# A four-layer graph network: batch loops written out in a row, indices read in place

### Which function is being tuned?

```python
# layer 0: attention, softmax over the edges of one source
e = leaky(s_src[src] + s_dst[dst]); v = exp(e - max(segment_max(e, src), 0))
out = segment_sum(v / segment_sum(v, src)[src] * (h @ W.T)[dst], src)
# layer 1: attention over the edges of one destination, then
h_neigh = segment_sum(alpha * h_msg[src], dst)
out = leaky(h + h_neigh + (h * h_neigh) @ W2 + b2)
# layer 2: three rounds of
agg = segment_sum(h[src] * (src != dst), dst)
h = relu(concat(agg @ W_conv + b_conv, h) @ W_upd + b_upd)
# layer 3: gated messages with edge features
z = concat(x[dst], x[src], edge_attr)
out = x + segment_sum(sigmoid(z @ W_f + b_f) * softplus(z @ W_s + b_s), dst)
```

### What does the change do?

`steps` becomes a plain Python loop: each of the 220 batches of a stage (and each bucket of the sort, each group of a scatter) is written out as instructions of its own, with constant addresses and constant wait counts, and no hardware loop is left. The block words are loaded ten at a time; the block numbers stay in registers. `gathers` and `scatter` read their indices where they lie, without staging copies and without the lag of one step; a gather waits for its own ring slot's last landing and for its consumption.

```diff
-def steps(eng, count, ring, lag, step, load=None, head=None):
+def steps(eng, count, ring, lag, step, load=None):
+    for s in range(count + lag):
         if load is None:
             step(s, s % ring)
         else:
-            step(s, s % ring, load.words(s, 1)[0] if load.lag <= s < count + load.lag else None)
-    head = head or -(-max(lag, 1) // ring)
-    for s in range(head * ring):
-        peeled(s)
-    if count > head * ring:
-        with eng.Fori(head, count // ring) as i:
-            words = load.words(i * ring, ring) if load else None
-            for r in range(ring):
-                step(i * ring + r, r, *([words[r]] if load else []))
-    for s in range(count, count + lag):
-        peeled(s)
+            step(s, s % ring, load.word(s) if load.lag <= s < count + load.lag else None)
...
-    def words(self, s, n):
-        return self.nc.values_load_multi_w_load_instructions(
-            self.table[0:1, bass.ds(s - self.lag, n)], ...)[1]
+    def word(self, s):
+        b = s - self.lag
+        if b % GROUP == 0:                       # GROUP = 10
+            self.held = self.nc.values_load_multi_w_load_instructions(
+                self.table[0:1, b:b + GROUP], ...)[1]
+        return self.held[b % GROUP]
...
-                    place_pair(0)
-                    with dve.Fori(1, BUCKETS // 2) as i:
+                    for i in range(BUCKETS // 2):
                         place_pair(i)
...
         def scatter(pool, tag, home, table, first=0, count=COLS // SU):
...
-                    pool.tensor_copy(scatter_rec[:, r, :], record[:, bass.ds(...)])
-                    pool.tensor_copy(scatter_slot[:, r, :], v["slot"][:, bass.ds(...)]).then_inc(staged, 1)
...
+                if s >= SR:
+                    pool.wait_ge(sent[r], (s - r) // SR * (16 * SU))
+                for c in range((first + s) * SU, (first + s + 1) * SU):
+                    pool.indirect_dma_start(
+                        out=target, out_offset=bass.IndirectOffsetOnAxis(ap=v["slot"][:, c:c + 1], axis=0),
+                        in_=record[:, c * REC:(c + 1) * REC], in_offset=None).then_inc(sent[r], 16)
+            steps(pool, count, SR, 0, step)
...
-        def gathers(pool, tag, sources, freed, ring=RING):
-                    for table, idx, stage, place, got in sources:
-                        last = pool.tensor_copy(stage[:, r, :], idx[:, bass.ds(s * U, U)])
-                    last.then_inc(staged, 1)
-                if past(s, 1):
-                    q, before = s - 1, (r - 1) % ring
-                    if past(s, ring + 1):
-                        pool.wait_ge(freed, q - (ring - 1))
-                    pool.wait_ge(staged, q + 1)
-                    hold_wait(pool, passed)
...
+        def gathers(pool, sources, freed, ring=RING):
+                if s >= ring:
+                    for table, idx, place, got in sources:
+                        pool.wait_ge(got[r], s // ring * (16 * U))
+                    pool.wait_ge(freed, s - (ring - 1))
+                for k in range(U):
+                    t = s * U + k
+                    for table, idx, place, got in sources:
+                        pool.indirect_dma_start(
+                            out=place[:, r, k, :], out_offset=None, in_=table,
+                            in_offset=bass.IndirectOffsetOnAxis(ap=idx[:, t:t + 1], axis=0)).then_inc(got[r], 16)
+            steps(pool, BATCHES, ring, 0, step)
```

More of the change, by code:

```diff
@@ L54 @@
 SLOPE = 0.2
+GROUP = 10
 SU = 8
@@ L61 @@
 DBATCHES = NB // DB
-def steps(eng, count, ring, lag, step, load=None, head=None):
-    def peeled(s):
+def steps(eng, count, ring, lag, step, load=None):
+    for s in range(count + lag):
         if load is None:
@@ L90, in __init__ @@
         self.nc, self.eng, self.table, self.lag = nc, eng, table, lag
-    def words(self, s, n):
-        return self.nc.values_load_multi_w_load_instructions(
-            self.table[0:1, bass.ds(s - self.lag, n)], engines=[self.eng.engine], min_val=0, max_val=0x3F3F3F3F,
-            skip_runtime_bounds_check_because="a word holds four numbers below 64")[1]
+    def word(self, s):
+        b = s - self.lag
+        if b % GROUP == 0:
+            self.held = self.nc.values_load_multi_w_load_instructions(
+                self.table[0:1, b:b + GROUP], engines=[self.eng.engine], min_val=0, max_val=0x3F3F3F3F,
+                skip_runtime_bounds_check_because="a word holds four numbers below 64")[1]
+        return self.held[b % GROUP]
     def blocks(self, word):
@@ L166, in gnn @@
                   "noloop": sb("dst_noloop", [P, TILES]), "edge": sb("dst_edge", [P, TILES], I32)}
-        stage_idx = sb("stage_idx", [P, ARING, U], I32)
-        stage_edge = sb("stage_edge", [P, RING, U], I32)
         sorted_src = dram("sorted_src", [P, PITCH * REC])
@@ L503, in _ @@
                         scatter(pool, *scatter_of)
-        scatter_rec = sb("scatter_rec", [P, SR, SU * REC])
-        scatter_slot = sb("scatter_slot", [P, SR, SU], I32)
         def scatter(pool, tag, home, table, first=0, count=COLS // SU):
             v = sort_views(home)
-            staged, passed = sem(f"{tag}_staged"), sem(f"{tag}_passed")
             sent = [sem(f"{tag}_sent{r}") for r in range(SR)]
@@ L516, in step @@
             def step(s, r):
[L517 to L524, removed]
-                if past(s, 1):
-                    before = (r - 1) % SR
-                    pool.wait_ge(staged, s)
-                    hold_wait(pool, passed)
[L529 to L536, removed]
+                if s >= SR:
[5 more added lines that the diff above has]
+            steps(pool, count, SR, 0, step)
             for r in range(SR):
@@ L846, in _ @@
                             sp.wait_ge(stored[r], 16 * (DBATCHES // 2))
-        def gathers(pool, tag, sources, freed, ring=RING):
-            staged, passed = sem(f"{tag}_staged"), sem(f"{tag}_passed")
+        def gathers(pool, sources, freed, ring=RING):
             def step(s, r):
-                if within(s, BATCHES):
-                    if past(s, ring):
-                        for table, idx, stage, place, got in sources:
-                            pool.wait_ge(got[r], (s // ring if isinstance(s, int) else (s - r) // ring) * (16 * U))
-                    for table, idx, stage, place, got in sources:
-                        last = pool.tensor_copy(stage[:, r, :], idx[:, bass.ds(s * U, U)])
-                    last.then_inc(staged, 1)
-                if past(s, 1):
-                    q, before = s - 1, (r - 1) % ring
-                    if past(s, ring + 1):
-                        pool.wait_ge(freed, q - (ring - 1))
-                    pool.wait_ge(staged, q + 1)
[L869 to L877, removed]
+                if s >= ring:
[9 more added lines that the diff above has]
+            steps(pool, BATCHES, ring, 0, step)
         def arrived(eng, got, s, r, per):
@@ L920, in _ @@
                 def _(pool):
-                    gathers(pool, tag, [(table, order["idx"], stage_idx, ring, got)], mixed, ARING)
+                    gathers(pool, [(table, order["idx"], ring, got)], mixed, ARING)
                 @block.vector
@@ L1081, in _ @@
                 def _(pool):
-                    gathers(pool, tag, [(table, by_dst["idx"], stage_idx, ring, got)], mixed)
+                    gathers(pool, [(table, by_dst["idx"], ring, got)], mixed)
                 @block.vector
@@ L1160, in _ @@
                 def _(pool):
-                    from_table = (table, by_dst["idx"], stage_idx, ring, got)
-                    from_edges = (edge_rows, by_dst["edge"], stage_edge, ering, edge_got)
+                    from_table = (table, by_dst["idx"], ring, got)
+                    from_edges = (edge_rows, by_dst["edge"], ering, edge_got)
                     ordered = is_in_order(pool)
                     with pool.If(ordered == 0):
-                        gathers(pool, tag, [from_table, from_edges], joined)
+                        gathers(pool, [from_table, from_edges], joined)
                     with pool.Else():
-                        gathers(pool, tag + "o", [from_table], joined)
+                        gathers(pool, [from_table], joined)
                 @block.sync
```

### Where does the old version spend its time?

How to read it: one execution, slowest core, us unless ns; L and a number is a source line. 1 busy time by engine, 2 the same in 40 slices (tenths; PEclk the granted TensorE clock), 3 DMA queues, 4 the chain that set the end, 5 groups by cost and what they waited for, 6 DMA issues and landing times. The chain is left out here.

```text
span 10572.8 us, 146531 instructions
## 1 busy us (share of the span) xinstructions
PE 4934.4 (47%) x30116; PEld 4456.5 (42%) x30117; DVE 4822.7 (46%) x17155; ACT 2438.5 (23%) x5186; POOL 6356.1 (60%) x7667
## 2 busy tenths in 40 slices
PE   0000016777746666653333333333433335788877
PEld 0000015666646666642232232222322224777776
DVE  8560024445455555563333333333333335666666
ACT  0000013333323333330000010000100003777776
POOL 0587766666635555526666656666566662666665
PEclk9999958888878888875555565555655557999998
DMA  0000011111111111101111111111111111333333
GB/s 10 26 1 2 9 27 43 42 42 43 42 37 41 40 40 41 40 23 47 45 44 44 43 52 44 43 44 45 49 43 44 44 45 52 110 111 111 107 109 103
DMA packets 394944, 509.76 MB, mean 48 GB/s; under 512 B 129159, under 2 KB 293464, under 8 KB 394296
## 3 DMA queue, kind: packets, MB, share of 16 engines
q0 software_dynamic: 210000, 409.42, 14.2%
q1 hardware_dynamic: 184680, 98.02, 3.2%
HBM read 474.45 MB, written 33.38 MB: 48 GB/s over the span
## 5 line engine op out<-in xcount | busy, mean ns | idle before, releaser
L872 POOL DMA_INDIRECT rings<-tab,stage_idx x5280 | 5168.3, 979 | 2912.4 <-issue 1400.7
L1120 PE MATMUL r_o<-rings 128*128 128x128 f32 x5280 | 1321.7, 429 | 2615.5 <-DVE slab_acc L1107 1928.4
L1120 PEld LDWEIGHTS r_o<-rings 128*128 128x128 f32 x5280 | 1136.5, 318 | 2800.4 <-DVE slab_acc L1107 2088.7
L1107 DVE TENSOR_TENSOR slab_acc<-slab_acc,r_o 128x128 f32 x2640 | 758.6, 287 | 1743.8 <-issue 1604.2
L1098 DVE TENSOR_SCALAR rings<-lane,dst_noloop 128x128 f32<-128x128 f32 x2640 | 797.3, 303 | 789.8 <-issue 712.2
L530 POOL DMA_INDIRECT sorted_src<-scatter_rec,scatter_slot x832 | 861.9, 1036 | 248.4 <-issue 234.2
L1014 PE MATMUL a_x<-quarter,rings 128*128 128x128 f32 x3520 | 934.6, 351 | 66.9 <-issue 66.9
L771 ACT ACTIVATE rings<-slab_acc 128x256 f32 (+1 forms) x78 | 31.9, 409 | 3950.0 <-PEq L1076 3950.0
L957 DVE SCALAR_TENSOR_TENSOR slab_acc<-slab_acc,slab_b,a_o 128x129 f32 x1760 | 608.7, 346 | 633.9 <-remote 357.9
L1016 PE MATMUL a_x<-own,quarter 128*128 x3520 | 816.4, 318 | 47.3 <-issue 45.9
L1013 PE MATMUL a_x<-far_bf,slab_b 128*128 128x128 bf16 x1760 | 431.6, 245 | 677.8 <-DVE slab_b L943 443.8
(11 more groups left out here) (308 smaller groups left out, 8635.4 us busy)
## 6 DMA issues: line engine op xcount, KB each, us to landing
rings<-tab,stage_idx POOLq DMA_INDIRECT x5280
rings<-in_edge SPq DMA_DIRECT2D x880, 64.0 KB
sorted_src<-scatter_rec,scatter_slot POOLq DMA_INDIRECT x832, 2.1
tab<-slab_a SPq DMA_DIRECT2D x78, 128.0 KB, 1.8
tab<-rings SPq DMA_DIRECT2D x52, 131.0 KB, 2.2
tab<-rings SPq DMA_DIRECT2D x26, 256.0 KB, 2.1
out<-slab_x SPq DMA_DIRECT2D x1, 3072.0 KB
sorted_src<-rings SPq DMA_DIRECT2D x1, 1760.0 KB, 15.9
```

Source lines behind the costliest of these rows:

```text
L872: pool.indirect_dma_start(out=place[:, before, k, :], out_offset=None, in_=table, in_offset=bass.IndirectOffsetOnAxis(ap=stage[:, before, ...
L1107: dve.tensor_tensor(acc, acc, op[r][:, k, :], ALU.add).then_inc(merged, 1)
L1120: last = pe.matmul(op[r][:, k, :], hot[r][:, k, :], ring[:, r4, k, :], start=True, stop=True)
```

### What were the times without the change?

| what | value |
|---|---|
| time, median of three runs | 9,022.83 us |
| profiled execution, span | 10,572.8 us |
| GpSimd (POOL) busy | 6,356.1 us, 60% |
| TensorE (PE) busy | 4,934.4 us, 47% |
| VectorE (DVE) busy | 4,822.7 us, 46% |
| ScalarE (ACT) busy | 2,438.5 us, 23% |
| DMA engines, mean busy in the `gated` stage | 0.38 |
| DMA engines, mean busy in the first attention | 0.17 |

### Did it help?

Run time went down by 2.2%.

The changed kernel took 8,821.87 us (median of four runs, 8,816.84 to 8,828.73) against 9,025.02 us for the kernel before beside it: a ratio of 0.9777, 95% interval 0.9763 to 0.9790. It is faster by some 200 us, where 490 us were forecast.

A forecast was written before the change was run, and what follows sets the result against it. The prediction took GpSimd's back-to-back gathers to bound the kernel. From 9,023 us it subtracted 80 (copies), 15 (scatter copies) and 400 (stalls from loop turns and address arithmetic), giving about 8,530 us, range 7,950 to 8,980 us.

The forecast's parts named there:

- GpSimd sets the pace of the edge stages: Six edge stages: 5,280 gathers of 979 ns, gaps of 0.30 us; 1,320 batches of 5.12 us take 6,750 us.
- The copies cost 0.06 us a batch: GpSimd's staging copies: removing them saves some 0.06 us a batch, 80 us in all, and about 15 us in the scatters.
- Loop turns and address arithmetic: Loop overhead, VectorE's spread-stage issue waits reaching GpSimd through a ring of four: about a third of stalls, 400 us, removable.
- 1,328 us of stalls: GpSimd's idle time before gathers, 2,912.4 us, less 1,584 us for plain gaps of 0.30 us at 5,280 gathers.
- Waits for code: Written-out instructions: engines waiting 1.8 us at every third batch add 790 us, time near 9,320 us; chance of slower 0.13.

### Why was the prediction half right?

The main cause of the measured gain is the removal of the small index copies from GpSimd, the engine that sets the pace; writing out the loops of the other engines brought 11 to 18 us of some 200. With the copies (and their one step of lag) put back alone the kernel took 9,019.36 us, level with the 9,020.34 us of the kernel before; with GpSimd's part of the change alone, and hardware loops on all other engines, it took 8,832.68 us, within 11 us of the whole change.

- **GpSimd sets the pace of the edge stages, some 1.28 us a gather (979 ns and a gap of 0.30 us):** right. After the change a gather in `spread` starts every 1.25 us (0.94 us and a gap of 0.30 us), and a batch of four takes 5.00 us. The gathers themselves did not change, as said.
- **The copies cost 0.06 us a batch, 95 us in all with the scatters:** the mechanism was right and the size was too small, about 175 us measured. The kernel before was profiled a second time (span 9,001.2 us), and that profile is used here. From the first gather to the last the kernel before took 7,418.9 us (1,534.3 to 8,953.2) in it and the changed one 7,261.9 us (1,512.6 to 8,774.5): 157 us over 1,320 batches, 0.12 us each. The balance of GpSimd's rows agrees: 319.2 us of copies (272.2 + 47.0) and 20.5 us of longer gathers (5,135.1 against 5,114.6), less 181 us of gaps that the copies had partly covered (idle time before gathers and copies of 1,956.7 us before, 2,137.6 us after). The gaps are what the prediction saw; it missed that the gather behind a copy is itself longer (0.97 us and a gap of 0.30 or 0.31 us, against 0.94 and 0.30), and it priced every stage by one batch of the first attention. In `gated`, from first gather to last, 1,243.4 us became 1,181.4 us (7,709.8 to 8,953.2, and 7,593.1 to 8,774.5), 62 us or 0.28 us a batch; copies ran 408 ns there on average, against some 0.2 us in the other stages. The sort gave 18 us: with the sort alone put back the kernel took 8,840.00 us. The 157 and the 18 us are nearly all of the 178 us by which the spans of the two profiles differ (9,001.2 and 8,822.9 us); the other 20 us of the measured gain stand in no trace.
- **Loop turns and address arithmetic (with the copy's step of lag), 400 us:** this is the step that failed. The term was a third of stalls read from a profiled execution of 10,572.8 us. Profiled again, the same kernel took 9,003.11 us, and VectorE's issue waits in the spread stages were 11.8 and 0.2 us instead of 1,604.2 and 712.2 us; the idle time before gathers was 1,426.6 us, less than the 1,584 us that the prediction set aside for plain gaps. The stalls belonged to that one execution. What the loops of the other engines cost in an ordinary one is 11 us beside the changed GpSimd (8,832.68 against 8,821.87 us) and 18 us beside the old one (9,020.34 against 9,002.34 us with them written out); putting GpSimd's loop back beside the copies cost nothing (9,002.34 us against 9,019.36 us with the copies alone). The prediction saw that the profile was too long by 1,550 us, about as much as the 1,328 us of stalls that it found, and still let a third of them be real; the sum without that term, 8,930 us, would have erred the other way by 108 us.
- **Waits for code as the way to a slower kernel:** they did not come on the engine that sets the pace. The two instruction queues brought 8.05 MB (4.59 + 3.46) against 2.33 MB before, and GpSimd's gathers inside the stages kept their 0.30 us.

The Trainium skill says, in "SBUF — State Buffer", section "Summary: rules for kernel authors", that when VectorE has two SBUF inputs while a GpSimd operation reads SBUF, the one issued second fully blocks until the first has finished. The trace of `gated` before agrees: a copy that started 0.05 us into a VectorE operation with two inputs ended with it, after 0.67 us, and one that started behind such an operation took 0.19 us. In the whole stage 85 copies started inside that operation and took 0.69 us on average, against 0.20 us for the 91 that met no VectorE operation; 85 times the difference is an estimate of 42 of the 62 us. No run took that operation away, so this share was not measured by a time.

How the copy's own time and its step of lag, which holds a batch's gathers back to the turn behind its copy, share the gain was not separated by a run. In the second profile of the kernel before, GpSimd's gathers show next to no named waits (41.1 us for VectorE, 9.6 us for the copy, 9.4 and 3.4 us for TensorE), and the balance above closes to within 2 us of the 157 without any term for the lag; so the lag cost little, as far as the trace shows.

### What carries over to other kernels?

Find the engine whose operations follow one another without a wait and count what stands between them there: a copy of some 0.2 us per batch, with its step of lag, was worth 157 us here, while thousands of loop and address instructions on engines with slack were worth 11 to 18. Before a stall is priced, compare the span of the profiled execution with the kernel's time; where they differ by as much as the stalls add up to, take the stalls for the execution's own and use only the durations that repeat. A small operation on a busy engine should be priced in each stage by itself, since its time can double from one stage to the next, as from some 0.2 to 0.41 us here.

### What was not expected of the hardware?

The same kernel ran once 10,572.8 us and once 9,003.11 us under the profiler, with the same count of instructions (146,531) and nearly the same durations of its gathers (979 and 973 ns); GpSimd's busy time was the same as well (6,356.1 and 6,368.7 us), so that its extra time was idle time between instructions. The second execution had all the same loops, and kernels with a part of them were profiled at their own times too (spans of 8,997.9 and 8,830.4 us), so loops alone don't bring it about. What does stays open.

Code written out in a row shows no cost in the changed kernel, although the instructions brought in grew from 2.33 to 8.05 MB. One comparison goes the other way: with the copies kept, the kernel with GpSimd's batches written out as well took 9,019.36 us, and with GpSimd looped 9,002.34 us; these 17 us stay unexplained.
